# Two buffers for the scattered conv rows, and a square sum moved behind the quad's last copy

### What does this kernel compute?

```python
def _L0_ffn_ref(x, qweight, lut4, lut8, bias):
    e = jnp.linalg.norm(x, axis=-1) * LIN_SLOPE + LIN_INTER
    mask = e > EST_T
    w_l = dequant_kbit(qweight, lut4, B_L)
    w_h = dequant_kbit(qweight, lut8, B_H)
    y_l = jnp.einsum('bsi,oi->bso', x, w_l)
    y_h = jnp.einsum('bsi,oi->bso', x, w_h)
    y = jnp.where(mask[..., None], y_h, y_l) + bias
    return y
...
x = x + _L0_ffn_ref(_L0_cond_ref(x, itok_B_8_3872, ...), ...)
x = x + _L1_ffn_ref(_L1_cond_ref(x, ...), ...)
```

### Which lines change?

The conv rows get two buffers, used in turn by even and odd quads; `slot` gets a column for each, and the scatters a semaphore for each. So that the buffer is known in the code, the loops of VectorE, ScalarE and GpSimd now hold two quads to a pass. ScalarE's square sum follows the copies of unit 11 where it followed those of unit 9, and VectorE's comparison of the sums (`slots`) stands at unit 2 where it stood at unit 1. TensorE waits for the code copies ahead of its first transposes.

```diff
-        srow = act_f[:, 0:ROW]
+        srow = [act_f[:, ROW * i:ROW * i + ROW] for i in range(2)]
...
+            def scatter(q, row):
...
+                pl.indirect_dma_start(sorted_rows, bass.IndirectOffsetOnAxis(ap=slot[:, row:row + 1], axis=0), srow[row], None
+                                      ).then_inc(scattered[row], 16)
...
-            with pl.Fori(1, NQ) as q:
-                quad(q, False)
-            scatter(NQ - 1)
...
+            with pl.Fori(0, NQ // 2 - 1) as i:
+                quad(i * 2 + 1, 1, False)
+                quad(i * 2 + 2, 0, False)
+            quad(NQ - 1, 1, False)
+            scatter(NQ - 1, 1)
...
+            def quad(q, row, last):
+                for u in range(10):
                     take(q, u)
-                take(q, 9)
-                ac.wait_ge(ys_done, q + 2)
-                ac.activation(junk, ys, ACT.Square, accum_out=ssq[:, bass.ds(q, 1)]).then_inc(sq_done, 1)
                 if not last:
                     masked_rows(q + 1)
                 take(q, 10)
                 take(q, 11)
+                ac.wait_ge(ys_done, q + 2)
+                ac.activation(junk, srow[row][:, 0:L], ACT.Square, accum_out=ssq[:, bass.ds(q, 1)]).then_inc(sq_done, 1)
...
             pe.wait_ge(xm_done, 2)
+            pe.wait_ge(code_t_ready, 8)
             transposes(xm, 0, 0)
...
-                    if u == 1 and not first:
+                    if u == 2 and not first:
                         slots(q - 1)
                     if u == 6 and not first:
-                        places(q - 1)
+                        places(q - 1, 1 - row)
                     if u == 9:
 
                         ve.wait_ge(conv_done, q + 2)
                         ve.wait_ge(sq_done, q + 1)
-                        if not first:
-                            ve.wait_ge(scattered, q * 16)
+                        if not fresh:
+                            ve.wait_ge(scattered[row], pair * 16)
                             ve.sem_inc(held, 1)
-                        ve.tensor_tensor(ys, ps[:, 0:2, :].rearrange("p x l -> p (x l)"), mask, ALU.mult
+                        ve.tensor_tensor(srow[row][:, 0:L], ps[:, 0:2, :].rearrange("p x l -> p (x l)"), mask, ALU.mult
                                          ).then_inc(ys_done, 1)
...
-            with ve.Fori(1, NQ - 1) as q:
-                quad(q, False, False)
-            quad(NQ - 1, False, True)
+            quad(1, 0, 1, True, False, False)
+            with ve.Fori(1, NQ // 2 - 1) as i:
+                quad(i * 2, i, 0, False, False, False)
+                quad(i * 2 + 1, i, 1, False, False, False)
+            quad(NQ - 2, NQ // 2 - 1, 0, False, False, False)
+            quad(NQ - 1, NQ // 2 - 1, 1, False, False, True)
```

More of the change, by code:

```diff
@@ L122, in build_kernel @@
         ssq = sb("ssq", [P, NQ], F32)
-        slot = sb("slot", [P, 2], I32)
+        slot = sb("slot", [P, 3], I32)
         block_type = sb("block_type", [1, NB], I32)
@@ L160, in build_kernel @@
         xm = w2b[:, 2048:3072]
-        ys = act[:, :, :].rearrange("p k t -> p (k t)")[:, 0:L]
         code_t = w2b[:, 4096:6144].bitcast(I32).rearrange("p (k o) -> p k o", k=KC)
@@ L266, in build_kernel @@
         high_done = sem("high_done"); low_done = sem("low_done"); rank_full = sem("rank_full"); slot_done = sem("slot_done")
-        before_done = sem("before_done"); scattered = sem("scattered"); types_done = sem("types_done")
+        before_done = sem("before_done"); scattered = [sem("scattered0"), sem("scattered1")]; filled = sem("filled"); types_done = sem("types_done")
         bias_row_in = sem("bias_row_in"); y_rows_in = [sem("y_rows_in0"), sem("y_rows_in1")]
@@ L376, in _ @@
             sp.dma_start(lmask, a["cst"][:, C_LORA:C_LORA + P]).then_inc(lmask_in, 16)
-            sp.wait_ge(scattered, 16 * NB)
+            for row in range(2):
+                sp.wait_ge(scattered[row], 16 * (NQ // 2))
+            sp.wait_ge(filled, 16)
             slots = sorted_rows.rearrange("(j p) r -> j p r", p=P)
@@ L538, in _ @@
             pl.wait_ge(aw_full, 1)
-            def scatter(q):
+            def scatter(q, row):
                 pl.wait_ge(slot_done, q + 1)
@@ L544, in scatter, with quad @@
                 pl.sem_inc(held, 1)
-                pl.indirect_dma_start(sorted_rows, bass.IndirectOffsetOnAxis(ap=slot[:, 0:1], axis=0), srow, None
-                                      ).then_inc(scattered, 16)
-            def quad(q, first):
+                pl.indirect_dma_start(sorted_rows, bass.IndirectOffsetOnAxis(ap=slot[:, row:row + 1], axis=0), srow[row], None
+                                      ).then_inc(scattered[row], 16)
+            def quad(q, row, first):
                 pl.wait_ge(xq_in, q * 64 + 64)
@@ L565, in quad @@
                     if pr == 3 and not first:
-                        scatter(q - 1)
-            quad(0, True)
+                        scatter(q - 1, 1 - row)
+            quad(0, 0, True)
             pl.wait_ge(pe_k, 1)
-            pl.memset(srow[:, L:ROW], 0.0).then_inc(fill_made, 1)
+            for row in range(2):
+                pl.memset(srow[row][:, L:ROW], 0.0).then_inc(fill_made, 1)
+                pl.wait_ge(fill_made, row + 1)
             pl.memset(fill[:, 0:ROW], 0.0).then_inc(fill_made, 1)
-            pl.wait_ge(fill_made, 2)
+            pl.wait_ge(fill_made, 3)
             pl.wait_ge(sort_in, 16)
             pl.tensor_copy(fill[:, L:L + 2].bitcast(I32), sc[:, S_FILL:S_FILL + 2]).then_inc(fill_made, 1)
-            with pl.Fori(1, NQ) as q:
-                quad(q, False)
-            scatter(NQ - 1)
+            with pl.Fori(0, NQ // 2 - 1) as i:
[3 more added lines that the diff above has]
+            scatter(NQ - 1, 1)
             pl.wait_ge(slot_done, NQ + 1)
-            pl.wait_ge(fill_made, 3)
-            pl.indirect_dma_start(sorted_rows, bass.IndirectOffsetOnAxis(ap=slot[:, 1:2], axis=0), fill, None
-                                  ).then_inc(scattered, 16)
+            pl.wait_ge(fill_made, 4)
+            pl.indirect_dma_start(sorted_rows, bass.IndirectOffsetOnAxis(ap=slot[:, 2:3], axis=0), fill, None
+                                  ).then_inc(filled, 16)
             x_flat = a["x"].rearrange("b h l -> (b h) l")
@@ L695, in masked_rows @@
                                   ).then_inc(px_free, 1)
-            def quad(q, last):
-                for u in range(9):
+            def quad(q, row, last):
+                for u in range(10):
                     take(q, u)
-                take(q, 9)
-                ac.wait_ge(ys_done, q + 2)
-                ac.activation(junk, ys, ACT.Square, accum_out=ssq[:, bass.ds(q, 1)]).then_inc(sq_done, 1)
                 if not last:
@@ L714, in _ @@
             masked_rows(0)
-            with ac.Fori(0, NQ - 1) as q:
-                quad(q, False)
-            quad(NQ - 1, True)
+            with ac.Fori(0, NQ // 2 - 1) as i:
+                quad(i * 2, 0, False)
+                quad(i * 2 + 1, 1, False)
+            quad(NQ - 2, 0, False)
+            quad(NQ - 1, 1, True)
             ac.wait_ge(mux[3], 12 * NQ + 1)
@@ L912, in quad @@
                     unit(q, u)
-                    if u == 0:
-                        pe.wait_ge(px_free, q * 2 + 4)
-                        pe.wait_ge(toe_hi_in, q * 64 + 64)
                     if u == 4 and not first:
@@ L919, in quad @@
                         pe.wait_ge(slot_done, q)
+                    if u == 0:
+                        pe.wait_ge(px_free, q * 2 + 4)
+                        pe.wait_ge(toe_hi_in, q * 64 + 64)
                     if u == 1:
@@ L1238, in slots, with places @@
                 ve.tensor_scalar(is_low, is_high, -1.0, 1.0, ALU.mult, ALU.add).then_inc(low_done, 1)
-            def places(q):
+            def places(q, row):
                 ve.wait_ge(rank_full, q + 1)
@@ L1244, in places, with quad @@
                 ve.sem_inc(held, 1)
-                ve.scalar_tensor_tensor(slot[:, 0:1], low_slot[:, bass.ds(q, 1)], is_low, ps[:, 0, 0:1],
+                ve.scalar_tensor_tensor(slot[:, row:row + 1], low_slot[:, bass.ds(q, 1)], is_low, ps[:, 0, 0:1],
                                         ALU.mult, ALU.add).then_inc(slot_done, 1)
                 ve.tensor_tensor(n_before, n_before, is_high, ALU.add).then_inc(before_done, 1)
-            def quad(q, first, last):
+            def quad(q, pair, row, fresh, first, last):
                 ve.wait_ge(mux[3], q * 12 + 1)
@@ L1286, in quad @@
                         ve.wait_ge(sq_done, q + 1)
-                        if not first:
-                            ve.wait_ge(scattered, q * 16)
+                        if not fresh:
+                            ve.wait_ge(scattered[row], pair * 16)
                             ve.sem_inc(held, 1)
-                        ve.tensor_tensor(ys, ps[:, 0:2, :].rearrange("p x l -> p (x l)"), mask, ALU.mult
```

(16 more changed lines are left out.)

### What does the profiler show before the change?

How to read it: one execution, slowest core, us unless ns; L and a number is a source line. 1 busy time by engine, 2 the same in 40 slices (tenths; PEclk the granted TensorE clock), 3 DMA queues, 4 the chain that set the end, 5 groups by cost and what they waited for, 6 DMA issues and landing times.

```text
span 1244.0 us, 22501 instructions
## 1 busy us (share of the span) xinstructions
PE 1060.4 (85%) x7798; PEld 735.8 (59%) x7798; DVE 562.3 (45%) x1259; ACT 252.8 (20%) x684; POOL 309.5 (25%) x261
## 2 busy tenths in 40 slices
PE   0005999899889888959999999979999789999998
PEld 0003556565556565634444444479999668677776
DVE  5984887788878887830001122252220012321211
ACT  3194222221222122210000000042221440100000
POOL 6832444343334343313332333310000000000000
PEclk9998999989999999979999999989999998999999
DMA  5123455655555655346554343172411540332221
GB/s 120 55 88 102 140 166 165 169 170 153 145 169 162 168 173 154 107 157 180 151 148 124 111 111 111 51 167 65 45 13 67 197 157 1 97 114 93 97 93 51
DMA packets 181046, 149.53 MB, mean 120 GB/s; under 512 B 117021, under 2 KB 145181, under 8 KB 180872
## 3 DMA queue, kind: packets, MB, share of 16 engines
q1 hardware_dynamic: 167672, 121.57, 35.4%
q0 software_dynamic: 7472, 26.88, 6.3%
q10 hardware_dynamic: 5856, 0.44, 0.3%
HBM read 117.27 MB, written 33.68 MB: 121 GB/s over the span
## 4 chain that ended last, share of the span: by engine, by line
PE 74%; DVE 8%; issue 6%; ACT 5%; DMA 5%; ACTq 1%; DVEq 0%; SPq 0%; POOLq 0%; POOL 0%
PE ps L1002 26%; PE ps L972 19%; PE ps L878 12%; PE ps L894 8%; DMA sorted_rows<-act,slot 4%; PE ps L1039 2%; PE ps L1095 2%; DVE ps L1274 2%; PE ps L958 1%; ACT w L662 1%; ACT w L669 1%; PE ps L887 1%; DVE w L1165 1%; DVE w L1163 1%; PE ps L1027 1%
## 5 line engine op out<-in xcount | busy, mean ns | idle before, releaser
L878 PEld LDWEIGHTS ps<-ruv,act 128*128 128x128 bf16 x3072 | 191.1, 101 | 143.3 <-ACT w L685 78.2
L878 PE MATMUL ps<-ruv,act 128*128 128x136 bf16 x3072 | 221.5, 228 | 40.8 <-ACT w L685 40.8
L1274 DVE COPY_PREDICATED ps<-w,ps 128x384 f32<-128x384 uint8 (+7 forms) x768 | 211.3, 325 | 71.9 <-PE ps L878 63.4
L972 PE MATMUL ps<-w,act 128*128 x544 | 238.3, 596 | 0.9 <-ACT act L727 0.8
L1002 PE MATMUL ps<-mt,xs 128*128 128x512 f32 x768 | 185.8, 401 | 0.0
L559 POOL TENSOR_TENSOR ruv<-w,cst 128x408 bf16<-128x408 bf16 x128 | 119.5, 957 | 243.4 <-PE ps L878 177.6
L972 PEld LDWEIGHTS ps<-w,act 128*128 128x128 f32 x544 | 102.6, 191 | 123.9 <-issue 123.9
L1002 PEld LDWEIGHTS ps<-mt,xs 128*128 128x128 f32 x768 | 145.8, 190 | 36.9 <-issue 7.4
L894 PE MATMUL ps<-ruv,w 128*32 128x512 f32 (+3 forms) x1536 | 155.4, 499 | 11.0 <-DMA ruv<-k_pad 8.6
L1002 PE MATMUL ps<-w2t,xs 128*128 128x356 f32 (+1 forms) x864 | 141.5, 326 | 3.3 <-DVE w2t L1371 3.3
L1002 PEld LDWEIGHTS ps<-w2t,xs 128*128 128x128 f32 x864 | 141.2, 189 | 3.5 <-issue 3.5
(11 more groups left out here) (200 smaller groups left out, 822.8 us busy)
## 6 DMA issues: line engine op xcount, KB each, us to landing
ruv<-k_pad SPq DMA_DIRECT2D x128, 256.0 KB, 4.0
act<-code_lo SPq DMA_DIRECT2D x128, 128.0 KB
act<-x_rows SPq DMA_DIRECT2D x32, 512.0 KB, 4.2
ruv<-sorted_rows SPq DMA_DIRECT2D x17, 520.0 KB, 3.5
w<-in_x SPq DMA_DIRECT2D x64, 128.0 KB, 5.0
out_rows<-act SPq DMA_DIRECT2D x16, 512.0 KB, 2.9
w<-in_L_ffn_W SPq DMA_DIRECT2D x8, 512.0 KB, 4.8
w<-in_L_cond_W SPq DMA_DIRECT2D x8, 512.0 KB, 5.0
```

The costliest lines, as they stand in the source:

```text
L878: mm = pe.matmul(ps[:, 2 + 2 * j + g, at:at + A17 * 8], oh[pr % 2][:, g, k * P:k * P + P], lb[pr % 2][:, g, part].rearrange("p o a -> p (o ...
L972: mm = pe.matmul(ps[:, bank, :], y_t[j % 2][:, k], w01[:, bass.ds(kind * (KC * L) + (L * k + TC * half), TC)], start=(k == 0), stop=(k == ...
L1274: ve.copy_predicated(rows[:, :, :, 0:w], m.unsqueeze(3).broadcast_to([P, 2, 8 * (end - first), w]), rows[:, :, :, w:2 * w]).then_inc(mux[s ...
```

### What were the times without the change?

| | |
|---|---|
| time, median of 3 runs | 1248.11 us (1245.79 to 1253.18) |
| the profiled execution's own time | 1246.09 us |
| its span in the profile | 1244.0 us |
| TensorE matmul (PE) busy | 1060.4 us, 85% |
| VectorE (DVE) busy | 562.3 us, 45% |
| ScalarE (ACT) busy | 252.8 us, 20% |
| GpSimd (POOL) busy | 309.5 us, 25% |
| mean granted TensorE clock | 0.969 |

### What was expected?

TensorE was taken to set the quad loop's pace, idling once per quad behind VectorE's scatter wait. 12 us gained less 2 us lost made 10 us, forecasting 1236 us, range 1215 to 1245.

### Did it help?

The edit cost 0.72% of the run time.

The kernel after takes 1255.77 us (1251.41 to 1260.44, 11 runs) against 1248.2 us before in the same comparison: ratio 1.0072, 95% interval 1.0056 to 1.0087, so 7.6 us slower by the medians. The profiled execution's span is 1251.9 us against 1244.0 us.

What follows compares the result with a forecast made beforehand.

Steps and rivals of the forecast that it cites:

- The sum: Over the whole kernel: 12 us gained from the scatter wait less 2 us lost at the end, 10 us faster.
- strongest way to end slower: Doubled loop bodies of VectorE, ScalarE and GpSimd: seven passes each stall about 4 us fetching code, adding 28 us, 1266 us.
- The wait for the scatter: VectorE before masking conv rows, on TensorE's path: two buffers remove it, gaining 0.8 us a quad, 15 times, 12 us.
- The clock: TensorE after each idle gap: a shorter gap keeps granted clock up, about 1 us a quad, 15 us or more; one in three.
- The next limit: GpSimd's next weights in the quad loop: first pair ready about 1 us before TensorE wants it; under 1 us gain fits.
- The square at the end: After the last unit's copies: the moved square (1.06 us) and the comparison behind it come later, 2 us lost.

### Why was the prediction wrong?

The forecast was 1236 us, 10 to 12 us faster; the kernel became 7.6 us slower (ratio 1.0072, interval 1.0056 to 1.0087). A quad is one turn of the work on four channels; it is measured from one masking of conv rows to the next.

- **The main cause.** To know the buffer in the code, the change put two quads into one pass of VectorE's loop, and at each of the five jumps back VectorE now stands idle for 3.2 to 4.5 us before the first instruction of the next quad. With that doubled loop alone, on the kernel before, there were five stalls again (2.9 to 3.6 us) and the kernel took 1265.55 us against 1247.04. With the kernel after left as it is, but VectorE's passes written out so that nothing jumps back, the stalls were gone, and the kernel took 1225 to 1232 us, 1.35% less than before. The loop of one quad shows no such idle time: 0.45 to 0.50 us before the same instruction, ended by VectorE's own last select.
- **The step that failed.** The sum (12 us gained, 2 lost) priced the longer loop bodies at nothing. The prediction had named them only as its strongest way to end slower, seven passes at 4 us on fetching code, 1266 us, with a chance of 0.07 for any slower outcome. The stall's size was about right; its likelihood was not, and a return costs more than its stall. VectorE has six passes, so five returns, and a quad with one took 31.31 us on average against 25.20 without: 6.1 us each, 30.6 us together, more than the whole gain. Of the 6.1 us, 4.0 are idle time of TensorE, and 2.1 are its matmuls running longer: behind its wait of 4.18 us (to 399.74 us) the granted clock was 0.50 (1.2 GHz) over the next 4 us. The longer loops of GpSimd and ScalarE were no part of it: with these alone doubled the kernel took 1249.0 us, ratio 1.0014 (0.9988 to 1.0041).
- **That the stall is a wait for code** is read from the trace, and no run isolates it: in a stall from 390.7 to 395.2 us two packets of the instruction queue move between 391 and 393 us, and over the whole kernel that queue has 44 packets against 14. Packets alone are no sign of a stall, as the kernel with VectorE's passes written out has 29 and none of the stalls. The Trainium skill, "Runtime: NRT & Kernel Launch", section "Instruction fetch mechanics", says that an engine fetches its code ahead in sequence only, and that a taken branch to a target outside the small stretch it holds must wait for a transfer. The traces agree: 3.2 to 4.5 us at the jump, no idle time before the same instructions in straight code. How long a body may be before its return stalls wasn't tried.
- **The wait for the scatter** (VectorE's 14.3 us in 15 waits before it masks the conv rows) was forecast to go and to take 0.8 us of TensorE's idle time with it in each quad, 12 us. It went, and the ten quads without a stall average 25.20 us against 26.54. But TensorE's idle time fell by less than forecast. With VectorE's passes written out, where all fifteen quads average 25.25 us, the stretch of the fifteen is 19.3 us shorter than before; by the profile's busy times 11.7 us of that are shorter matmuls and 7.6 us less idle time of TensorE (length of the stretch, then TensorE's busy time, with the granted clock third from the end; the kernel before, then the passes written out):

```profile
139.31:537.37 398.06, 356.14 (x4496) 235.72 (x4494) 320.49 (x930) 86.77 (x420) 150.72 (x149) 0.96 0.54 156
139.14:517.88 378.74, 344.40 (x4494) 222.75 (x4492) 327.86 (x931) 87.65 (x420) 162.10 (x149) 1.00 0.57 164
```

- **The clock** gave the larger part, and it stood outside the sum: the prediction gave one chance in three that a shorter gap would keep it up, for 15 us or more. It also read the low clock as following each idle gap, which the trace of before doesn't show: of its fourteen quads with a gap of 2.2 to 2.8 us before TensorE goes on, nine have a granted clock of 0.93 or 0.94 over the quad and five have 1.00 (2.4 GHz). With the two buffers that gap is 1.4 to 1.7 us, and all ten quads without a stall have 1.00. With the square moved alone the gap stays and most quads have 0.94, so this is the buffers' doing.
- **The next limit** was named, but reckoned to leave room: a gain of under 1 us was to fit before TensorE wants GpSimd's next weights. It didn't fit. TensorE, which didn't wait for them before, now waits 0.83 us in the quad of 389 us, 9.0 us in 12 waits in all.
- **The square at the end** was priced at 2 us. From the last masking to the last scatter the kernel after takes 10.52 us against 9.45, 1.07 us more; with the square moved alone 10.92 us, and that kernel was 0.19% slower (interval 0.07 to 0.31%).

The spans add up so: ten quads gain 1.34 us each (13.4), five lose 4.77 each (23.9), net 10.5 us lost; 1.25 us gained before the first masking, 1.07 lost at the loop's end, and 2.4 us gained behind it, which no run here explains. That makes the 7.9 us between the spans.

### What carries over to other kernels?

Two buffers that make a hardware loop hold two passes are not free: look at the idle time before the first instruction behind the jump back, on each engine whose loop body has grown (here it was VectorE, which has the longest list of the three), and count it once for each return. Here the wait that was taken away was worth 1.3 us a quad, with the clock that came back, and the return cost 6.1 us every second quad; the same buffers with straight code on that one engine gave the gain. Here the stall, which is probably one of code loading, shows as "issue" ahead of the first instruction of the body, with packets of the instruction queue inside it. And count a wait that goes away as time gained only as far as the next wait lets it: VectorE's 14.3 us of waits went, and with straight code TensorE's idle time fell by 7.6 us.

### What did the runs show of the hardware?

Straight code of fifteen quads on VectorE ran without a stall at any turn, while a loop body of two quads stalled at each of its five returns (2.9 to 4.5 us in two kernels) and one of a single quad at none.

A gap of 2.2 to 2.8 us in TensorE's work, once a quad, came with a low clock in nine of fourteen quads of the kernel before: over the 4.2 us behind the gap of 2.67 us at 382 us the granted clock was 0.59. A gap of 1.4 to 1.7 us came with full clock in each quad that had no longer one.

The four bit instructions of a quad (VectorE's first, which take single bits out of the weight codes) took 1.43 us in most quads of the straight code and 1.53 us behind the stall of 395 us, against 0.63 to 0.64 us in the kernel before. In both of these cases GpSimd was at work on its weights at the same time (in the straight code for 4.40 us from 421.35, over the bits at 424.67). In two quads of the straight code GpSimd's four instructions ended within 0.3 us of the start of the bits (at 350.82 and 375.64 us, bits from 350.60 and 375.41), and there the bits took 0.72 us. The timeline of GpSimd in the straight code:

```profile
421.35 4.40 POOL L560 TENSOR_TENSOR ruv<-w,cst 128x408 bf16<-128x408 bf16 x4 [4.33 <-DMA w<-lut_parts]
```

The Trainium skill, "GPSIMD Engine Reference", section "1. Specifications", says that GpSimd shares its way into the SBUF with VectorE and lists the kinds of VectorE instruction that contend. The slower bits under GpSimd's work would fit that, but whether these instructions are of the kinds listed no run shows, and none took the two apart.
